# Attention and feed-forward block: last feed-forward products on VectorE alone, scales of up and gate found one after the other, two output tiles into another bank

**Trace summary.** The page is one execution under the profiler, slowest core; times in us unless marked ns, Lnnn a source line. Parts: engine busy times, 40 slices in busy tenths (PEclk is TensorE's granted clock), DMA queues, the critical chain, the costliest instruction groups (busy, mean ns, idle before and its releaser), DMA issues.

```text
span 1490.2 us, 21405 instructions
## 1 busy us (share of the span) xinstructions
PE 1364.7 (92%) x7728; PEld 748.0 (50%) x7728; DVE 931.3 (62%) x1207; ACT 574.3 (39%) x681; POOL 953.1 (64%) x414
## 2 busy tenths in 40 slices
PE   6899999999999999999999999999999789599138
PEld 3544554555455544554545554554455344277127
DVE  6656555655565566656665566566666875658971
ACT  2233343334343343334333343343343334247530
POOL 0367776777777778777777677777776678402330
PEclk9999999999999999999999999999999999699659
DMA  4000000000000000000000000000001000000001
GB/s 115 8 5 1 1 12 5 1 1 12 5 1 1 6 12 1 1 1 15 1 1 2 16 1 1 1 15 1 1 1 47 1 1 1 22 0 0 0 0 57
DMA packets 24439, 13.96 MB, mean 9 GB/s; under 512 B 13962, under 2 KB 24076, under 8 KB 24332
## 3 DMA queue, kind: packets, MB, share of 16 engines
q1 hardware_dynamic: 24332, 12.53, 3.1%
HBM read 10.29 MB, written 2.10 MB: 8 GB/s over the span
## 4 chain that ended last, share of the span: by engine, by line
PE 76%; DVE 16%; issue 3%; ACT 3%; POOL 2%; DMA 1%; SPq 0%; DVEq 0%; ACTq 0%; POOLq 0%
PE scores L937 24%; PE ob L937 24%; PE desk L937 17%; PE mb L937 10%; DVE mx L659 6%; DVE desk L697 3%; DVE lanes L817 2%; DVE gate L891 1%; DVE o_sb L700 1%; PE scores L954 1%; ACT q_hi L498 1%; ACT k_hi L498 1%; DVE up L867 0%; POOL gate L473 0%; DVE st L639 0%
## 5 line engine op out<-in xcount | busy, mean ns | idle before, releaser
L448 POOL TENSOR_TENSOR psum_p<-psum_p,ring 128x1024 f32<-128x1024 f32 (+1 forms) x352 | 836.7, 2377 | 163.9 <-ACT ring L544 130.3
L659 DVE TENSOR_REDUCE mx<-mb 128x2 f32<-128x804 f32 (+1 forms) x498 | 494.0, 992 | 358.3 <-PE mb L937 357.5
L544 ACT ACTIVATE ring<-scores 128x1024 f32<-128x1024 f32 (+1 forms) x416 | 406.6, 1025 | 530.6 <-PE scores L937 522.5
L937 PE MATMUL ob<-ring,v_pair 128*64 128x512 f32 (+1 forms) x1664 | 406.6, 606 | 1.0 <-ACT o_sb L555 0.8
L937 PE MATMUL mb<-k_hi,q_hi 64*128 64x402 f32 (+1 forms) x996 | 208.3, 414 | 27.0 <-DVE mx L659 18.8
L937 PEld LDWEIGHTS mb<-k_hi,q_hi 64*128 64x128 f32 x996 | 93.8, 184 | 258.9 <-DVE mx L659 164.2
L444 POOL TENSOR_TENSOR psum_p<-ring 128x1024 f32<-128x1024 f32 x32 | 75.6, 2363 | 200.1 <-ACT ring L544 184.8
L937 PEld LDWEIGHTS ob<-ring,v_pair 128*64 128x64 f32 (+1 forms) x1664 | 101.0, 136 | 184.3 <-issue 159.4
L937 PE MATMUL scores<-q_hi,k_hi 64*128 64x512 f32 (+1 forms) x832 | 166.7, 396 | 0.6 <-DMA shift<-nmT 0.6
L937 PE MATMUL scores<-q_hi,k_lo 64*128 64x512 f32 (+1 forms) x832 | 166.4, 394 | 0.0
L937 PE MATMUL scores<-shift,shift_one 64*128 64x512 f32 (+1 forms) x832 | 165.8, 393 | 0.0
(11 more groups left out here) (157 smaller groups left out, 1038.2 us busy)
## 6 DMA issues: line engine op xcount, KB each, us to landing
xacc<-in_x SPq DMA_DIRECT2D x4, 512.0 KB, 6.6
out<-xacc SPq DMA_DIRECT2D x4, 512.0 KB, 3.0
v_pair<-in_ctx SPq DMA_DIRECT2D x2, 768.0 KB
w_k<-in_L_xattn_Wk SPq DMA_DIRECT2D x16, 64.0 KB, 2.0
w_q<-in_L_xattn_Wq SPq DMA_DIRECT2D x16, 64.0 KB, 2.0
w_v<-in_L_xattn_Wv SPq DMA_DIRECT2D x16, 64.0 KB, 2.0
w_o<-in_L_xattn_Wo SPq DMA_DIRECT2D x8, 128.0 KB, 2.1
shift<-nmT SPq DMA_DIRECT2D x64, 2.0 KB
```

The source lines that it names most:

```text
L448: nc.gpsimd.tensor_tensor(acc, acc, ring[0:rows, i % RING, :], ALU.add).then_inc(added, 1)
L544: nc.scalar.activation(ring[0:rows, i % RING, :], sc[i % 2][0:rows, :], ACT.Exp, scale=SCALE)\
L659: nc.vector.tensor_reduce(mx[:, :, j, u], bank[:, :, 0:MPIECES[u][1]], AX.X, ALU.max)\
L937: return nc.tensor.matmul(out_, lhsT, rhs, start=start, stop=stop)
```

**Timings so far.**

| | before |
|---|---|
| median time | 1493.82 us |
| profiled execution | 1491.95 us, span 1490.2 us |
| TensorE (PE) busy | 1364.7 us, 92% |
| VectorE (DVE) busy | 931.3 us, 62% |
| ScalarE (ACT) busy | 574.3 us, 39% |
| GpSimd (POOL) busy | 953.1 us, 64% |

**Reference program.**

```python
x = x + tanh(g_xattn) * attention(layernorm(x), ctx)          # softmax over 1601 keys, then @ Wo
# feed-forward on the second layernorm:
def act_qdq(x):                       # one scale for the whole tensor
    scale = maximum(max(abs(x)) / 32767, 1e-12)
    return clip(round(x / scale), -32768, 32767) * scale
x_  = act_qdq(layernorm(x))
up   = act_qdq(x_ @ dequant(w_up).T)
gate = act_qdq(x_ @ dequant(w_gate).T)
sig  = clip(round(sigmoid(gate) * 65536), 0, 65535) / 65536
gate = act_qdq(gate * sig)
o    = act_qdq(gate * up)
x = x + tanh(g_ffn) * (o @ dequant(w_down).T)
```

**Modification.**

- The last output: its first half (`Oa3'`) and second half (`Ob3'`) are multiplied into the two halves of the bank `mb` in place of `desk`. The first half starts once two quarters are normalised (`o_norm`), the second after all four.
- Rounding of x: chunks 0 and 2 are rounded by ScalarE, chunks 1 and 3 by GpSimd as before.
- Scales: the maxima of up's tiles 4 and 5 are taken ahead of the gate-sigmoid work of those tiles. Up's scale is found by itself, with gate-sigmoid of tile 4 between its first and later steps; GS has its own search after tile 5. There are five searches in place of four.
- Products: ScalarE rounds all six tiles of up in place, in float32 (`+ ROUND`), and then makes int16 of gate's tiles 1 to 5; VectorE makes gate's tile 0. VectorE alone makes all six products with one operation, (up - ROUND) * int_b, and takes each maximum behind it. GpSimd's six operations and VectorE's three conversions of up are gone.

```diff
@@ -52,9 +52,6 @@
 TURNED_AT = [38, 39, 40, 47, 48, 49, 50, 51]
 LAYERNORM_AT = [36, 37, 40, 44, 48, 50]
 ACT_ROUNDS = [0, 1, 3, 4]
-POOL_TILES = [1, 3]
-DVE_UP = [0, 2, 4]
-DVE_TILES = [it for it in range(FT) if it not in POOL_TILES]
 X, GATE, UP, GS, OUT = range(5)
 
 
@@ -120,11 +117,6 @@
 
     return [(c, q) for c in range(1 if first else 0, CHUNKS) for q in range(4)
             if (TT * c + D_AT + 1) // 2 + q // 2 == d]
-
-
-def ug_made(it):
-
-    return 2 * (it + 1) - sum(1 for t in DVE_UP if t <= it)
 
 
 assert sum(TWO_UNITS) == 2 * UNITS
@@ -271,11 +263,12 @@
         gm_part, gm_row, gm_step, gm_bc, gm_ready = (
             sem(f"gm_{n}") for n in ("part", "row", "step", "bc", "ready"))
         gm_unit = sem("gm_unit")
-        x_range, x_dev, x_cen, xq_ready = sem("x_range"), sem("x_dev"), sem("x_cen"), sem("xq_ready")
+        x_range, x_dev, x_cen = sem("x_range"), sem("x_dev"), sem("x_cen")
+        xq_ready, o_norm = [sem(f"xq_ready{n}") for n in range(2)], sem("o_norm")
         fg_full, fg_free = sem("fg_full"), sem("fg_free")
         g0_int, w_split, x_split = sem("g0_int"), sem("w_split"), sem("x_split")
         g_int, sg_ready, s_int, gs_ready = sem("g_int"), sem("sg_ready"), sem("s_int"), sem("gs_ready")
-        u_int, ug_int, o_made, o_pool = sem("u_int"), sem("ug_int"), sem("o_made"), sem("o_pool")
+        u_rnd, gs0_int, gs_int, o_made = sem("u_rnd"), sem("gs0_int"), sem("gs_int"), sem("o_made")
         o_rnd, o_rnd2, o_quant = sem("o_rnd"), sem("o_rnd2"), sem("o_quant")
         wd_full, wd_free = sem("wd_full"), sem("wd_free")
         dn_full, dn_free, y_out = sem("dn_full"), sem("dn_free"), sem("y_out")
@@ -295,7 +288,7 @@
             if n < 24:
                 kt, c = n % 2, n % 8 // 2
                 src = [((xn if n < 16 else xn2)[:, 4 * c + j, kt * P:(kt + 1) * P], P) for j in range(4)]
-                return (src, xn_ready, 4 * c + 4) if n < 16 else (src, xq_ready, c + 1)
+                return (src, xn_ready, 4 * c + 4) if n < 16 else (src, xq_ready[c % 2], c // 2 + 1)
 
         def weights_from(n):
 
@@ -458,21 +451,14 @@
             window(PAIRS - 1)
 
 
-            for c in range(CHUNKS):
+            for c in range(1, CHUNKS, 2):
                 xc = xn2[:, 4 * c:4 * c + 4, :]
                 pool.wait_ge(x_cen, 4 * c + 4)
-                nc.gpsimd.tensor_scalar(xc, xc, 1.0, ROUND, ALU.mult, ALU.add).then_inc(xq_ready, 1)
+                nc.gpsimd.tensor_scalar(xc, xc, 1.0, ROUND, ALU.mult, ALU.add).then_inc(xq_ready[1], 1)
             for it in range(FT):
 
                 pool.wait_ge(sg_ready, it + 1)
                 nc.gpsimd.tensor_scalar(int_s[it % 2], sig[it % 2], SIG, 0.0, ALU.mult, ALU.add).then_inc(s_int, 1)
-            for n, it in enumerate(POOL_TILES):
-
-                pool.wait_ge(ug_int, ug_made(it))
-                nc.gpsimd.tensor_scalar(up[:, it, :], int_a[it % 2], 1.0, 0.0, ALU.mult, ALU.add).then_inc(o_pool, 1)
-                nc.gpsimd.tensor_scalar(gate[:, it, :], int_b[it % 2], 1.0, 0.0, ALU.mult, ALU.add).then_inc(o_pool, 1)
-                pool.wait_ge(o_pool, 3 * n + 2)
-                nc.gpsimd.tensor_tensor(gate[:, it, :], gate[:, it, :], up[:, it, :], ALU.mult).then_inc(o_pool, 1)
 
 
         @block.scalar
@@ -580,6 +566,11 @@
             act.wait_ge(stats, 2 * TOK)
             nc.scalar.activation(sd[:, :], mv[:, :, 1], ACT.Sqrt, bias=epst[:, :]).then_inc(sd_ready, 1)
             for n in range(16, N_TURNED):
+                if n % 4 == 0:
+                    c = n % 8 // 2
+                    xc = xn2[:, 4 * c:4 * c + 4, :]
+                    act.wait_ge(x_cen, 4 * c + 4)
+                    nc.scalar.activation(xc, xc, ACT.Copy, bias=ROUND).then_inc(xq_ready[0], 1)
                 dst, cols = turned_to(n)
                 act.wait_ge(turned, n + 1)
                 nc.scalar.activation(dst, quad[n % 4], ACT.Copy, bias=-ROUND).then_inc(x_split, 1)
@@ -615,15 +606,15 @@
                                      scale=scb[:, GATE, 0:1]).then_inc(sg_ready, 1)
             act.wait_ge(gm_ready, 3)
             for it in range(FT):
-                if it - 2 in POOL_TILES:
-                    act.wait_ge(o_pool, 3 * POOL_TILES.index(it - 2) + 2)
-                elif it >= 2:
-                    act.wait_ge(o_made, DVE_TILES.index(it - 2) + 1)
-                if it not in DVE_UP:
-                    nc.scalar.activation(int_a[it % 2], up[:, it, :], ACT.Copy, scale=scb[:, UP, 1:2])\
-                      .then_inc(ug_int, 1)
-                nc.scalar.activation(int_b[it % 2], gate[:, it, :], ACT.Copy, scale=scb[:, GS, 1:2]).then_inc(ug_int, 1)
+                nc.scalar.activation(up[:, it, :], up[:, it, :], ACT.Copy, bias=ROUND,
+                                     scale=scb[:, UP, 1:2]).then_inc(u_rnd, 1)
             act.wait_ge(gm_ready, 4)
+            for it in range(1, FT):
+                if it >= 2:
+                    act.wait_ge(o_made, it - 1)
+                nc.scalar.activation(int_b[it % 2], gate[:, it, :], ACT.Copy, scale=scb[:, GS, 1:2])\
+                  .then_inc(gs_int, 1)
+            act.wait_ge(gm_ready, 5)
             for it in ACT_ROUNDS:
                 nc.scalar.activation(gate[:, it, :], gate[:, it, :], ACT.Copy, bias=ROUND,
                                      scale=scb[:, OUT, 1:2]).then_inc(o_rnd, 1)
@@ -678,7 +669,8 @@
                     c, u = int(name[2]), "ab".index(name[1])
                     dve.wait_ge(desk_full, desk_before(p, name) + 1)
                     dst = xacc[:, 4 * c + 2 * u:4 * c + 2 * u + 2, :]
-                    nc.vector.scalar_tensor_tensor(out=dst, in0=desk[:, :].rearrange("p (a m) -> p a m", m=M),
+                    bank = mb[:, u * CHUNK:(u + 1) * CHUNK] if isinstance(p, int) and p == PAIRS else desk[:, :]
+                    nc.vector.scalar_tensor_tensor(out=dst, in0=bank.rearrange("p (a m) -> p a m", m=M),
                                                    scalar=tg[:, 0:1], in1=dst, op0=ALU.mult, op1=ALU.add)\
                       .then_inc(desk_free, 1)
                 if k == "W":
@@ -700,6 +692,8 @@
                 op = nc.vector.tensor_tensor(o, o, desk[:, cols], ALU.mult)
                 if q == 3:
                     op.then_inc(desk_free, 1)
+                elif isinstance(p, int) and p == PAIRS:
+                    op.then_inc(o_norm, 1)
 
             def quantise_weights(step):
 
@@ -805,7 +799,7 @@
             window(PAIRS - 1, 1, last=True)
             for q in range(4):
                 normalise(PAIRS * CHUNKS - 1, q, PAIRS, "D3'")
-            for name in OUT3:
+            for name in OUT3[1:]:
                 desk_piece(PAIRS, name, 0)
                 if name[0] == "O":
                     first_tile = TOK - 4 + 2 * "ab".index(name[1])
@@ -826,7 +820,7 @@
                 nc.vector.tensor_reduce(big[:, n:m], mb[0:1, 0:(m - n) * P].rearrange("a (t p) -> a t p", p=P),
                                         AX.X, ALU.max).then_inc(gm_step, 1)
                 dve.wait_ge(gm_step, 5 * k + 1)
-                dve.wait_ge(gm_unit, k)
+                dve.wait_ge(gm_unit, min(k, 2) if k < 4 else 3)
                 nc.vector.scalar_tensor_tensor(out=raw[:, n:m], in0=big[:, n:m], scalar=1.0 / QMAX,
                                                in1=unit[:, n:m], op0=ALU.mult, op1=ALU.mult).then_inc(gm_step, 1)
                 dve.wait_ge(gm_step, 5 * k + 2)
@@ -883,38 +877,43 @@
             global_scales(1, GATE, GATE + 1)
             nc.vector.tensor_scalar(int_a[0], gate[:, 0, :], scb[:, GATE, 1:2], None, ALU.mult).then_inc(g0_int, 1)
             dve.wait_ge(g0_int, 1)
-            for it in range(FT):
-                dve.wait_ge(fg_free, 4 * FT + 4 * (it + 1))
-                lane_maxima(UP, it, up[:, it, :])
-
+            def gate_sigmoid(it):
                 dve.wait_ge(s_int, it + 1)
                 nc.vector.scalar_tensor_tensor(out=gate[:, it, :], in0=int_s[it % 2], scalar=SIG - 1,
                                                in1=int_a[it % 2], op0=ALU.min, op1=ALU.mult).then_inc(gs_ready, 1)
                 dve.wait_ge(gs_ready, it + 1)
                 lane_maxima(GS, it, gate[:, it, :])
-            largest(UP, GS + 1, 3 * FT, FT)
-
+
+            for it in range(FT):
+                dve.wait_ge(fg_free, 4 * FT + 4 * (it + 1))
+                lane_maxima(UP, it, up[:, it, :])
+
+                if it < FT - 2:
+                    gate_sigmoid(it)
+            largest(UP, UP + 1, 3 * FT - 2, FT)
             nc.vector.tensor_copy(unit[:, UP:UP + 1], sc1[:, X, 0:1])
             nc.vector.tensor_scalar(unit[:, GS:GS + 1], sc1[:, GATE, 0:1], 1.0 / SIG, None, ALU.mult)\
               .then_inc(gm_unit, 1)
-            global_scales(2, UP, GS + 1)
-            for n, it in enumerate(DVE_TILES):
+            gate_sigmoid(FT - 2)
+            global_scales(2, UP, UP + 1)
+            gate_sigmoid(FT - 1)
+            largest(GS, GS + 1, 3 * FT, FT)
+            global_scales(3, GS, GS + 1)
```

(42 more changed lines are left out.)

**After the run.** New time over old: 0.9955, so close to no change.

| | before | after |
|---|---|---|
| median time, six runs each | 1492.71 us | 1484.85 us |
| range of the runs | 1488.69 to 1494.49 | 1482.17 to 1487.58 |
| ratio of the times | | 0.9955, 95% interval 0.994 to 0.997 |
| profiled span | 1490.2 us | 1485.0 us |
| VectorE busy | 931.3 us | 926.7 us |

The ratio says 1492.71 x 0.0045 = 6.7 us less, between 4.5 and 9.0; the medians lie 7.9 us apart. Each range is some 5.5 us wide, so the spans of the two profiles alone can't give the gain. Cut into stages they can say where it came from.

A forecast was written before the change was run, and what follows sets the result against it. Behind attention, chains of VectorE, ScalarE and single-lane steps were taken to bound the kernel, TensorE mostly waiting. Gains of 2.1 + 0.9 + 4.7 = 7.7 us took 1493.8 to 1486.1 us, range 1483.0 to 1489.8.

The forecast's parts named there:

- the largest term: Scales and products: VectorE makes all products without GpSimd, so the last search starts at 1430.9, not 1435.6; 4.7 us gained.
- the last output half: Last output: the first half's multiplication starts after two quarters, so VectorE's wait of 2.17 us goes; about 2.1 us gained.
- the rounding of x: Centring of x: half of GpSimd's rounding moves to ScalarE, shortening sixteen centring operations of 7.42 us; about 0.9 us gained.
- the second search's end: Scales: GS's own search, 2.7 us long, ends at 1402.0 us, 1.6 us later than the search before.
- the first product's maximum: Products: VectorE has finished tile 0 by 1407.8 us, then needs 4.5 us a tile for five more.
- ScalarE's first tile: Products: ScalarE rounds up's six tiles from 1394.8 to 1406.3 us and has gate's tile 1 at 1408.3 us.
- The split of the search: Scales: up's scale found early and GS searched separately, ending at 1402.0 us against 1400.4; 1.6 us later.
- The down projection to the end: Down projection behind the last search: claimed unchanged, with no gain or loss counted.
- The rival in which mixed float32 and int16 operands hold all six products at 3.85 us: Products: all six stay at 3.85 us, not 2.3; 9.3 us come back, kernel 1495.4 us; no separate chance given.

The follow-up runs named there:

- the kernel of 46.99 us: The kernel before with only the last output halves in the other bank and two of four chunks of x rounded by ScalarE; 1487.88 us, ratio 0.9972.

**Why the prediction was right, and where a term was off.**

The time was forecast as 1486.1 us from 1493.8, 7.7 us less; measured were 1484.85 us against 1492.71, with a ratio of 0.9955 (0.994 to 0.997) that stands for 6.7 us, between 4.5 and 9.0. Runs of one kernel scatter by more than 5 us, so that the sum came out within 1.3 us is in part luck. The stages say more: the largest term holds in its mechanism and its size, the last output half came to 2.4 us for 2.1, and the term that was off is the rounding of x.

**The main cause is that GpSimd left the products.** The forecast was that VectorE, although it takes over two more tiles, finishes the products sooner once each takes 2.3 us and not the 3.85 us seen beside GpSimd. With the products and the searches changed, and the last output and the rounding of x left as before, the kernel took 1485.89 us against 1491.87 us, ratio 0.9965 (0.9952 to 0.9977), and the stretch from the first gate-sigmoid product to the last search fell from 77.52 to 72.81 us. The forecast for this step was 4.7 us, and 4.71 were measured. Counted from the first gate-sigmoid product, the marks that the forecast named on the way (the second search's end, the first product's maximum, ScalarE's first tile) lie within 0.3 us of where it put them. Operations of VectorE, GpSimd and ScalarE in the kernel before (start, us, engine, line, operation, idle before it) show what went:

```profile
1400.47 1.29 DVE L904 TENSOR_SCALAR ints<-up,scb 128x2048 int16<-128x2048 f32 x1
1402.58 2.29 DVE L908 TENSOR_TENSOR gate<-ints 128x2048 f32<-128x2048 int16 x1 [0.82 <-ACT ints L625]
...
1407.11 2.21 DVE L904 TENSOR_SCALAR ints<-up,scb 128x2048 int16<-128x2048 f32 x1
...
1415.44 3.22 DVE L904 TENSOR_SCALAR ints<-up,scb 128x2048 int16<-128x2048 f32 x1
1418.69 3.86 DVE L908 TENSOR_TENSOR gate<-ints 128x2048 f32<-128x2048 int16 x1
...
1428.27 2.79 DVE L908 TENSOR_TENSOR gate<-ints 128x2048 f32<-128x2048 int16 x1 [1.20 <-ACT ints L625]
```

```profile
1406.34 1.90 POOL L472 TENSOR_SCALAR up<-ints 128x2048 f32<-128x2048 int16 x1 [15.78 <-ACT ints L625]
1408.20 2.86 POOL L473 TENSOR_SCALAR gate<-ints 128x2048 f32<-128x2048 int16 x1
1411.15 6.42 POOL L475 TENSOR_TENSOR gate<-gate,up 128x2048 f32<-128x2048 f32 x1
1417.55 2.87 POOL L472 TENSOR_SCALAR up<-ints 128x2048 f32<-128x2048 int16 x1
1420.38 3.92 POOL L473 TENSOR_SCALAR gate<-ints 128x2048 f32<-128x2048 int16 x1
1424.39 4.52 POOL L475 TENSOR_TENSOR gate<-gate,up 128x2048 f32<-128x2048 f32 x1
```

```profile
1424.34 2.00 ACT L623 ACTIVATE ints<-up,scb 128x2048 int16<-128x2048 f32 x1 [7.45 <-POOL gate L473]
```

VectorE's account of the stretch behind the search adds up. Before, it lasted from 1400.47 to 1435.61, 35.14 us, with three conversions of 1.29, 2.21 and 3.22 us, four products of 2.29, 3.85, 3.86 and 2.79 us, six maxima and two waits of 0.82 and 1.20 us. After, from 1402.34 to 1431.17, it is 28.83 us. Four terms make the 6.3 us between them:

- Operations that shared their time with GpSimd ran longer by 0.92 + 1.93 + 1.56 + 1.57 + 0.50 = 6.5 us, against the 1.29 and 2.29 us that the same forms take alone. That is gone.
- The waits for ScalarE shrank from 2.02 to 0.18 us: 1.8 us. Of these, 1.20 us are GpSimd's as well, since ScalarE had waited 7.45 us for it to free a buffer. The 0.82 us are ScalarE's first conversion behind the search, which the early rounding of up takes out of the way.
- Two conversions fewer: 2.6 us. This isn't GpSimd's part: ScalarE now rounds all of up.
- Two more products on VectorE: 4.6 us given back.

The second search took 1.6 of the 6.3 us again, which leaves 4.7. By this account GpSimd's leaving is worth 6.5 + 1.2 - 4.6 = 3.1 us, the largest part, and ScalarE's rounding of all of up 2.6 + 0.6 = 3.2 us less the 1.6 of the second search, 1.6. No kernel was run with only one of the two.

Moving work onto the engine that sets the pace was therefore a gain, since GpSimd had cost VectorE more by working beside it (6.5 us and a wait of 1.2) than it took off its hands (4.6 us). With four GpSimd multiplications put beside the products of the changed kernel, for which nothing waits, the stage grew by 6.3 us, to 79.09, and the one run took 1490.78 us. So the stretching alone is large enough for all that was gained there. The Trainium skill, in "SBUF — State Buffer", section "Who interferes with whom", has GpSimd share a pair of SBUF ports with VectorE, which an instruction takes whole while the other side blocks, and counts VectorE's operations with two SBUF inputs, and those in its two-port modes, as contending and its reductions as not. This case's traces agree. In the kernel before, the stretched conversions ended 1.08 and 1.09 us, and the stretched products 2.13 to 2.15 us, behind the GpSimd operation that was already running when they began; alone they take 1.29 and 2.29. With the four multiplications, the four products of 5.57 and 3.37 us ended some 2.15 us behind theirs. Every maximum took 2.27 to 2.29 us, beside GpSimd or not.

**The split of the search was counted as a cost, and it is one.** Up's scale is found early and gate-sigmoid's by a second search. The forecast put the scale of gate-sigmoid at 1402.0 us where the joint search had ended near 1400.4, 1.6 us later; from the first gate-sigmoid product to the start of VectorE's first conversion it took 1402.34 - 1358.36 = 43.98 us against 1400.47 - 1358.09 = 42.38, 1.60 us more. The early scale, with up's six tiles rounded by 1406.4 us, buys back only 0.5 of that: with one joint search and ScalarE alternating between the two tensors the stage took 71.76 us, 1.05 less than the changed kernel's 72.81, and the kernel 1482.21 us (four runs). ScalarE needs 3.8 us for a tile's two operations and VectorE 4.5, so behind the first tile ScalarE keeps ahead with no head start.

**The last output half.** The forecast was a gain of 2.1 us, the wait of 2.17 us for TensorE, since two normalised quarters are enough to start the first half's multiplication. Measured from the first reciprocal behind attention to the first addition are 4.80 us in all four kernels with the new bank, and 7.05 in both without: 2.25 us, and a further 0.1 us up to the centring. The kernel before with only this part and the rounding of x changed took 1487.88 us against 1491.87, ratio 0.9972 (0.9961 to 0.9983): 4.2 us for the two together, between 2.5 and 5.8, where the forecast has 3.0.

**The rounding of x.** This term was forecast as 0.9 us: half of what GpSimd's rounding, going on beside VectorE's centring, costs it. The sixteen centring operations fell from 7.42 to 6.12 us, 1.30 us. Before, three of GpSimd's four operations began while the centring ran, 2.01 us apart. Of the two that GpSimd keeps, the trace of the changed kernel shows one beside the centring, which ended at 1305.66 us, and one behind it:

```profile
1302.31 1.28 POOL L457 TENSOR_SCALAR up<-up 128x1024 f32<-128x1024 f32 x1 [18.48 <-DVE up L861]
1305.75 1.05 POOL L457 TENSOR_SCALAR up<-up 128x1024 f32<-128x1024 f32 x1 [2.16 <-DVE up L861]
```

So two of three slow groups of four centring operations went, and not half of them. How much of the 1.30 us reaches the later stages can't be measured so finely. From the first centring to the first gate-sigmoid product it took 58.8 to 59.1 us in the four kernels with the split rounding, and 60.18 and 59.12 us in the two without. The two without disagree because TensorE's granted clock rose at other moments: the kernel before turned its last chunks of x at the high clock (0.93 granted from 1304 to 1308 us) and then began the products at 1.2 GHz (0.50 from 1308 to 1312 us), while the one with only the products and searches changed was at 0.50 from 1304 to 1308 us and at 1.00 from 1312 us. The mean difference is 0.8 us, the range 0.0 to 1.4.

**What the forecast left out.** The down projection to the end was called unchanged, and its instructions are; yet it took 48.48 us before, 47.71 after, and 46.99 to 48.31 in the others. It starts at the low clock each time, and the clock rises at different moments behind its first matmul: the first sixteen took 6.42 us before, and 5.00 us in the kernel of 46.99 us, which is 1.4 of the 1.5 us between the two. I take it for scatter that the change neither makes nor removes; no kernel was profiled twice. Attention differs more: over six profiles it ended between 1281.28 and 1285.82 us. The rival in which mixed float32 and int16 operands hold all six products at 3.85 us and the kernel at 1495.4 us didn't come true: all six took 2.28 or 2.29 us once GpSimd was idle. Without these two stages the traces give 2.4 + 0.8 + 4.7 = 7.9 us, inside the interval of 4.5 to 9.0.

**What to carry to other kernels.**

Price an engine's help by what it does to the others: the same form's shortest and longest duration in one trace (2.29 and 3.86 us here, 1.29 and 3.22 us), set against who else was busy, tells what sharing costs, and it can exceed the work taken over. Before a search or a scale is split so that a helper may start early, compare rates: where the helper's 3.8 us a tile already beats the 4.5 us of the engine it feeds, the early start saves only the wait for the first tile (0.5 us here), and the second search cost 1.6 us. Where runs scatter by 5 us, a gain of this size is found by cutting profiles into stages at the same instructions and comparing several kernels stage by stage.

**What the runs showed of the hardware that was not expected.**

- How much a VectorE operation loses to GpSimd depends on what GpSimd is in the middle of. With four GpSimd multiplications put beside the products of the changed kernel, the first product started 1.27 us behind a multiplication of 4.69 us and took 5.57 us, so it ended 2.15 us behind it, nearly a whole product of 2.29 us. In the following ones the two engines fell into step, 5.60 us for a product and a maximum in place of 4.52. All nine stretched operations, five in the kernel before and four here, fit one rule: the operation ends almost its whole own duration behind the GpSimd operation that was running when it began (0.14 to 0.21 us short of it). So a long GpSimd operation costs a waiting VectorE operation all that is left of it.
- GpSimd loses as well. In the changed kernel a GpSimd conversion that takes 1.91 us elsewhere took 3.69 us, having started 0.34 us behind a VectorE gate-sigmoid product, which kept its 2.27 us; it ended 1.76 us behind that product:

```profile
1382.61 1.90 POOL L461 TENSOR_SCALAR ring<-ring 128x2048 int32<-128x2048 f32 x1 [4.43 <-ACT ring L605]
1388.96 3.69 POOL L461 TENSOR_SCALAR ring<-ring 128x2048 int32<-128x2048 f32 x1 [4.46 <-ACT ring L605]
```

- The end of attention, at the same code, moved by 3 to 4 us from profile to profile (1282.10 and 1285.27 us for two kernels that are alike up to there). Part of it is there from the start: GpSimd's first operation in attention began at 59.95 us in the kernel before and at 61.88 us in the changed one. Of these 1.9 us, 1.4 are one group of sixteen small matmuls near 38 us, which took 2.05 us at a granted clock of 1.00 before and 3.49 us at 0.55 in the changed kernel. What moves the clock there, and the rest, stays open; no run was made for it.
